# A graph layer on one core: the last two parts of the edge work in finer steps, value sums from a column of ones, the bias in bf16, and sparser K/V tiles

## The chip, the cores and the metric

The kernel runs on one core of a Trainium2 chip. The metric is the device time of one execution in microseconds (us). The engines have short names in the rows below: PE is TensorE, PEld its loading of weights, DVE is VectorE, ACT is ScalarE, POOL is GpSimd and SP is SyncE, which issues DMAs and counts.

## What is computed

N = 3125 nodes with D = 256 features and 50000 weighted edges. The layer normalizes x, adds a graph sum and a linear-attention mix, and then a mixture of 16 experts. The change touches what makes the first sum:

```
xn  = layernorm(x)
h   = xn @ weight_l                                   # x: 3125 x 256
gnn = segment_sum(ew[:, None] * h[src], dst, N) + bias_l + xn @ weight_r + bias_r
q, k, v = xn @ wq.T, layernorm(xn @ wk.T), layernorm(xn @ wv.T)    # per head, 4 heads of 64
kv  = einsum("bhsd,bhse->bhde", k, v) / N
x   = x + gnn + (q @ kv) @ wo.T + bo
x   = x + ffn(layernorm(x))                           # 2 of 16 experts a node, not touched
```

## The kernel before

**Stages.** `edge_stage` takes the first 620 us, `moe_stage` the rest; the change is in the first alone. After a start (normalizing, h = xn @ weight_l written to memory) the edges are worked off in five parts (`PARTS`, columns of 125 edges). While one part is summed, VectorE and TensorE make the table of the next: the slot of each edge in an order by target bucket (25 buckets of 128 nodes), its source row and its weight.

**Steps.** The slots of a part come in groups of 256, two halves of 128. A step (L866, `add_pair`) sums one group into one bucket, so a group that holds edges of two buckets takes two steps: a part with `GROUPS[k]` groups has `PAIRS[k] = GROUPS[k] + 24` steps. The parts have 49, 59, 68, 68 and 73 steps and begin at steps 0, 49, 108, 176 and 244 (`J0`); there are 317 (`JT`).

For each step J:
- GpSimd has fetched the group's source rows from memory, one indirect DMA a half (L343), into a ring of 16 groups; SyncE counts what has landed (`arrived`, L307) and frees the ring (L312 to L314).
- ScalarE makes the spreading matrices of both halves (`spread_weights`, two Square, L412, and two Relu, L415), `LEAD` = 6 steps ahead. Every eighth step it loads eight bucket and group numbers into registers; VectorE and TensorE do the same for themselves (L598, L871).
- TensorE multiplies them with the fetched rows, a 128x256 fp32 matmul a half, into one of three PSUM tiles (L879). It waits for `arrived`, for `spread_made` and for the add of step J-3.
- VectorE adds the PSUM tile to the bucket's rows in `m.Y` (`add`, L604); it does so in its step J+2 (`LATE` = 2).

**Beside the steps.** From step 100, every sixth step, a K/V tile of 128 nodes is worked: `keys` on TensorE (L839), squares on ScalarE (L420), their sums on VectorE (L614), a root (L424), scaling (L619, L621), and `accumulate` on TensorE five steps after the keys (L847 for the products, L848 for the sums of v, L851 for the sums of k). At step `FOLD` = 252 VectorE folds them (L626 to L642), TensorE makes two weight products (L905, L911), and from step 264 on every second step has a `mix` (L858) of one node tile: a bias of three fp32 rows (L860) and two matmuls (L862) into bank 4 or 6 in turn; VectorE adds it three steps later (`add_mix`, L609). A mix waits until the add of the mix before last is done, since it takes the same bank. SyncE loads the first expert weights in the last part. All orders are written out step by step: each engine runs its own program in its own order, with semaphores between them.

Of the kernel before, what the change touches and what calls it, by code (L numbers as in the profile page):

```python
# [8 lines left out]
ALU = mybir.AluOpType  # L9
# [8 lines left out]
P = 128  # L18
N = 3125
D = 256  # L20
# [17 lines left out]
PAIRS = [g + NT - 1 for g in GROUPS]  # L38
# [4 lines left out]
LAST_HALF = [2 - (EP * n <= (2 * g - 1) * P) for n, g in zip(PARTS, GROUPS)]  # L43
GT, JT = sum(GROUPS), sum(PAIRS)
NGM, NPM, CWM = max(GROUPS), max(PAIRS), max(CODES)
# [175 lines left out]
def tile_at(J, first, every):  # L221

    i, r = divmod(J - first, every)
    return i if r == 0 and 0 <= i < NT else None


def edge_stage(nc, m):

    with ExitStack() as ctx:
# [14 lines left out]
        squares, kv = a.cut([2 * D]), a.cut([2 * D])  # L244
# [8 lines left out]
        spread, bits = ph.sb("spread", [RSP, 2, P]), ph.sb("slot_bits", [2, CWM], I32)  # L253
# [3 lines left out]
        fields = fields.rearrange("p (w x h g) -> p w x h g", w=2, x=3, h=2)  # L257
# [8 lines left out]
        bias_rows = ph.sb("bias_rows", [D])  # L266
# [7 lines left out]
                 "kv_used kv_folded mixed_psum mixed_ready weff_psum weff_ready mix_psum mix_added w1_in")  # L274
        s = {n: ph.sem(n) for n in names.split()}
        x_in, h_stored, landed = ph.sems("x_in", TI), ph.sems("h_stored", TB), ph.sems("landed", RING)
        w_total = 16 * 15
# [4 lines left out]
        b_ks, b_vs = m.bank[5][:, D:D + P], m.bank[5][:, D + P:D + P + DC]  # L282
# [5 lines left out]
        def _(sp):  # L288
# [14 lines left out]
            for k in range(PN):  # L303
                for g in range(GROUPS[k]):
# [3 lines left out]
                    if BACK <= G and G - BACK + RING < GT:  # L308
# [3 lines left out]
                        done = sp.value_load(rows[0:1, kb, 2, G - BACK - G0[kb]:G - BACK - G0[kb] + 1], min_val=1, max_val=JT)  # L312
# [34 lines left out]
        def _(act):  # L347
# [14 lines left out]
            for t, of in enumerate((m.bl, m.br, m.bo)):  # L362
                act.dma_start(bias_rows[t:t + 1, :], of.unsqueeze(0)).then_inc(s["w_loaded"], 16)
# [32 lines left out]
            def spread_weights(J):  # L396
                k = max(q for q in range(PN) if J0[q] <= J)
                j = J - J0[k]
# [5 lines left out]
                g = act.snap(place_of[j % 8], min_val=G0[k] + 1, max_val=G0[k] + GROUPS[k])  # L404
                g = act.snap(g - (G0[k] + 1), min_val=0, max_val=GROUPS[k] - 1)
                b = act.snap(bucket_of[j % 8], min_val=0, max_val=NT - 1)
                wait(act, s["paired"], J - RSP + 1)
# [3 lines left out]
                for h in range(2):  # L411
                    A.activation(to(h), numbers, ACT.Square, scale=-1.0, bias=field(0, h)).then_inc(s["act_link"], 1)  # L412
# [1081 lines left out]
```

## Time and profile before

| | us |
|---|---|
| median of 3 runs | 987.81 |
| lowest and highest of them | 987.77, 987.92 |
| the profiled execution | 987.27 |
| its span | 985.4 |
| edge stage, part 2 (264.8 to 382.2) | 117.4 |
| part 3 (382.2 to 503.9) | 121.7 |
| part 4 ahead of the mixes (503.9 to 531.6) | 27.7 |
| part 4 from there on (531.6 to 619.6) | 88.0 |

The span is from the first to the last instruction of the profiled execution. The parts are stretches of it; they begin with TensorE's first pair of a part. The busy time of an engine in a stretch, against its length, tells how near that engine is to setting the pace.

### The profile page before, as it was taken

The page shows a single profiled execution, that of the slowest core. Times are in us where ns is not written, and L with a number is a line of the kernel's source. Part 1 is how long each engine was busy: PE and PEld are TensorE (multiplying, and loading weights), DVE is VectorE, ACT ScalarE, POOL GpSimd, SP SyncE. Part 2 cuts the span into 40 slices and gives each one's busy share as a digit, 9 for nine tenths or more (in the row PEclk, how much of TensorE's full clock was granted, in tenths as well). Part 3 has the DMA queues.
Part 4 walks back from the last instruction along what each step waited for, and adds up shares of the span by engine and source line. Part 5 has one row for each costly group of instructions (what it writes and reads, how often), then busy time and mean ns, then how long its engine had stood idle before and what let it go on. Part 6 is the DMA issues. An engine that isn't in the chain of part 4 may idle for free. (4 is left out here: it accounts for less than half of the span.)

```text
span 985.4 us, 22374 instructions
## 1 busy us (share of the span) xinstructions
PE 849.7 (86%) x5062; PEld 707.1 (72%) x5064; DVE 574.4 (58%) x1863; ACT 665.3 (68%) x1857; POOL 539.3 (55%) x574
## 2 busy tenths in 40 slices
PE   2856877998799989998898999772999999999893
PEld 1744755875588767886677777671999999999782
DVE  5979987998488876885444333675223332222184
ACT  0726779999987899886999886440555555555551
POOL 1437767777677677766777770222355555555200
PEclk9976999999899999999999999655999999999997
DMA  8533333333233233322334671643233334335292
GB/s 272 186 107 99 100 97 103 100 100 108 87 102 94 87 107 104 98 89 90 106 105 149 215 257 46 224 181 125 73 104 108 107 104 111 104 107 104 90 300 81
DMA packets 72735, 121.50 MB, mean 123 GB/s; under 512 B 12917, under 2 KB 50947, under 8 KB 72611
## 3 DMA queue, kind: packets, MB, share of 16 engines
q0 software_dynamic: 26160, 71.47, 23.6%
q1 hardware_dynamic: 43499, 45.39, 15.0%
q10 hardware_dynamic: 2952, 3.20, 1.0%
q8 instruction: 51, 0.84, 0.3%
q14 instruction: 73, 0.60, 0.2%
HBM read 98.60 MB, written 21.42 MB: 122 GB/s over the span
## 5 line engine op out<-in xcount | busy, mean ns | idle before, releaser
L343 POOL DMA_INDIRECT w_all<-h_table,w_all x392 | 384.6, 981 | 154.6 <-issue 108.1
L879 PE MATMUL bank<-w_all,spread 128*128 x1268 | 321.6, 394 | 31.7 <-ACT spread L415 17.5
L879 PEld LDWEIGHTS bank<-w_all,spread 128*128 128x128 f32 x1268 | 234.8, 194 | 91.6 <-issue 62.8
L415 ACT ACTIVATE spread<-spread,w_all 128x128 f32<-128x128 f32 x634 | 274.3, 479 | 0.5 <-ACT spread L412 0.3
L412 ACT ACTIVATE spread<-node_numbers,w_all 128x128 f32 x634 | 216.4, 388 | 48.0 <-PE bank L879 31.1
L604 DVE TENSOR_TENSOR nodes<-nodes,bank 128x256 f32 x317 | 132.4, 418 | 102.2 <-PE bank L879 77.3
L1103 ACT ACTIVATE tile_work<-bank,b_columns 128x128 f32<-128x128 f32 x256 | 73.3, 368 | 112.2 <-PE bank L1216 101.8
L1203 PEld LDWEIGHTS bank<-tile_work,w_now 128*128 128x128 f32 x1024 | 126.0, 194 | 3.4 <-issue 0.2
L1203 PE MATMUL bank<-tile_work,w_now 128*128 128x128 f32 x1024 | 126.5, 277 | 0.1
L1216 PE MATMUL bank<-w_all,tile_work 128*128 x512 | 120.8, 379 | 0.0
L1050 POOL DMA_INDIRECT expert_out<-tile_work,put_row x64 | 62.5, 976 | 106.4 <-DVE tile_work L1396 103.2
L1216 PEld LDWEIGHTS bank<-w_all,tile_work 128*128 128x128 f32 x512 | 92.4, 190 | 10.1 <-issue 0.2
L1378 DVE COPY tile_work<-bank 128x256 f32<-128x256 f32 x64 | 27.2, 425 | 105.7 <-PE bank L1194 105.6
L1039 POOL DMA_INDIRECT tile_work<-z_rows,take_row x64 | 62.0, 969 | 38.8 <-DVE take_row L1368 19.6
L782 PE MATMUL bank<-column_codes,onehot_row 125*128 125x176 bf16 (+3 forms) x800 | 74.2, 241 | 9.0 <-DVE onehot_row L566 9.0
L782 PEld LDWEIGHTS bank<-column_codes,onehot_row 125*128 125x128 bf16 x800 | 64.4, 100 | 20.3 <-DVE onehot_row L566 10.5
L1091 ACT COPY w_now<-w_all 128x1024 f32 x64 | 67.6, 1058 | 11.1 <-PE bank L1186 11.0
L1396 DVE TENSOR_TENSOR tile_work<-bank,b_now 128x256 f32<-128x256 f32 x64 | 27.2, 425 | 77.0 <-PE bank L1216 75.7
L566 DVE TENSOR_TENSOR onehot_row<-w_all 125x512 bf16<-125x512 bf16 x200 | 71.4, 424 | 0.0
L560 DVE TENSOR_TENSOR column_codes<-onehot_group,w_all 125x440 bf16<-125x440 bf16 (+3 forms) x160 | 52.6, 374 | 1.4
L839 PE MATMUL bank<-w_all 128*128 128x512 f32 x100 | 47.5, 596 | 0.1
L1032 POOL DMA_DIRECT2D z_rows<-normed_nodes x25 | 13.5, 543 | 57.9 <-ACT normed_nodes L1072 57.4
(209 smaller groups left out, 918.7 us busy)
## 6 DMA issues: line engine op xcount, KB each, us to landing
w_all<-in_L_ffn_w_dram SPq DMA_DIRECT2D x32, 512.0 KB, 8.9
b_now<-in_L_ffn_b_dram SPq DMA_DIRECT2D x64, 128.0 KB, 2.9
h_table<-w_all SPq DMA_DIRECT2D x25, 256.0 KB, 2.1
w_all<-h_table,w_all POOLq DMA_INDIRECT x392
w_all<-expert_out SPq DMA_DIRECT2D x24, 256.0 KB, 4.4
z_rows<-normed_nodes POOLq DMA_DIRECT2D x25, 128.0 KB, 5.0
out_dram<-w_all SPq DMA_DIRECT2D x24, 128.0 KB, 3.2
nodes<-in_x_dram SPq DMA_DIRECT2D x4, 640.0 KB, 15.9
```

The lines of the kernel that those rows point to most:

```text
L343: G.indirect_dma_start(m.fetched[:, g_all % RING, h, :], None, m.h_table, bass.IndirectOffsetOnAxis(ap=index[:, k % 2, g, h:h + 1], axis=0 ...
L412: A.activation(to(h), numbers, ACT.Square, scale=-1.0, bias=field(0, h)).then_inc(s["act_link"], 1)
L415: A.activation(to(h), to(h), ACT.Relu, scale=field(2, h), bias=field(1, h)).then_inc(s["spread_made"], 1)
L566: last = V.tensor_tensor(rowhot[e, B % 2, x, :, :], iota2[e, 0:256, :], rows_at[:, x:x + 1, :].to_broadcast([EP, 256, 2]), ALU.is_equal)
L604: V.tensor_tensor(tile, tile, pair_tile[J % 3].unsqueeze(1), ALU.add).then_inc(s["added"], 1)
L782: last = T.matmul(place_bank[h][:, 0:CODES[k]], rowhot[e, B % 2, n // 2, h * P:(h + 1) * P, n % 2], cols[:, n // 2, :, n % 2], start=False ...
L879: last = T.matmul(pair_tile[J % 3], spread[:, J % RSP, h, :], m.fetched[:, bass.ds(at, 1), h, :].rearrange("p a d -> p (a d)"), start=(h = ...
L1050: G.indirect_dma_start(m.expert_out, bass.IndirectOffsetOnAxis(ap=put_i[:, j:j + 1], axis=0), y[:, j % YR, :], None).then_inc(put[j % YR], 16)
L1091: A.copy(w1_now[:, j % 2:j % 2 + 1, :, :].rearrange("p a c f -> p a (c f)"), m.w1_sb[:, bass.ds(expert_of(j), 1), :, :].rearrange("p a c f ...
L1103: last = A.activation(hT[:, j % 2, f * P:(f + 1) * P], b_hT[j % 2][:, f * P:(f + 1) * P], ACT.Relu, bias=b1_cols[:, bass.ds(expert * FC + ...
L1203: last = T.matmul(b_hT[j % 2][:, f * P:(f + 1) * P], w1_now[:, j % 2, c, f * P:(f + 1) * P], zT[:, j % 2, c * P:(c + 1) * P], start=(c == ...
L1216: last = T.matmul(b_y[j % 2][:, 0:D], hT[:, j % 2, f * P:(f + 1) * P], m.w2_sb[:, bass.ds(expert, 1), f, :].rearrange("p a f -> p (a f)"), ...
```

## The change

- **Finer steps in parts 3 and 4** (`FINE`). A step there works one unit of 128 slots, not a group of 256: 88 and 98 units, so 112 and 122 steps (68 and 73 before). All halves worked in steps go from 634 to 586, all steps from 317 to 410; the parts begin at steps 0, 49, 108, 176 and 288. ScalarE makes the matrices of two fine steps together.
- **K/V tiles** every seventh coarse or ninth fine step, in place of every sixth (`KV_AT`). The folding moves from step 252 to 303, the first mix from 264 to 323; the mixes still stand every second step. What stands a number of steps behind something else is doubled in the fine parts, so a mix is added six steps after it was made (`MIX_LATE`, 3 before).
- **Sums of v** come from a column of ones that stands beside the keys (129 columns in place of 128), and the two one-column matmuls of a tile (L848) go.
- **The bias** is split in three bf16 parts (`split_bias`, seven small operations on VectorE two steps ahead of the folding), which stand in rows 0 to 2, 32 to 34 and 64 to 66; one bf16 matmul over 67 rows adds it. Nine DMAs in place of three bring the rows, behind a memset.

```diff
+LAST_HALF = [2 - (EP * n <= (2 * g - 1) * P) for n, g in zip(PARTS, GROUPS)]
+FINE = (0, 0, 0, 1, 1)
+UNITS = [2 * (g - 1) + half if fine else g for g, half, fine in zip(GROUPS, LAST_HALF, FINE)]
+PAIRS = [u + NT - 1 for u in UNITS]
...
+PART_OF = [k for k in range(PN) for _ in range(PAIRS[k])]
+STEP_OF = [J for J in range(JT) for _ in range(1 if FINE[PART_OF[J]] else 2)]
+HALVES = list(itertools.accumulate(1 if FINE[k] else 2 for k in PART_OF))
...
-KV_FIRST, KV_EVERY = J0[2] - 8, 6
-FOLD = KV_FIRST + KV_EVERY * NT + 2
-MIX_FIRST, MIX_EVERY = FOLD + 12, 2
-W1_FIRST = FOLD - J0[PN - 1] + 14
-assert MIX_FIRST + MIX_EVERY * (NT - 1) + 3 < JT
+SLOW = [2 if FINE[k] else 1 for k in PART_OF]
+
+
+def kv_steps():
+
+    at, J = [], J0[2] - 8
+    for _ in range(NT):
+        at.append(J)
+        J += 9 if FINE[PART_OF[J]] else 7
+    return at, J
+
+
+KV_AT, FOLD = kv_steps()
+KEYS, SQUARE, REDUCE, ROOT, SCALE, GATHER = ({at + (fine if FINE[PART_OF[at]] else coarse): i for i, at in enumerate(KV_AT)}
+                                             for coarse, fine in ((0, 0), (1, 2), (2, 3), (3, 5), (4, 6), (5, 8)))
+LAST_SLOW = SLOW[-1]
+PROJECT, MIXED, WEFF, WEFF_ADD = FOLD + 2 * LAST_SLOW, FOLD + 4 * LAST_SLOW, FOLD + 6 * LAST_SLOW, FOLD + 9 * LAST_SLOW
+MIX_FIRST, MIX_EVERY, MIX_LATE = FOLD + 10 * LAST_SLOW, 2, 3 * LAST_SLOW
+MIX, MIX_ADD = {}, {}
+for i in range(NT):
+    MIX[MIX_FIRST + MIX_EVERY * i], MIX_ADD[MIX_FIRST + MIX_EVERY * i + MIX_LATE] = i, i
+W1_FIRST = (WEFF_ADD + 3 - J0[PN - 1]) // LAST_SLOW + 3
+assert max(MIX_ADD) < JT and FOLD >= J0[PN - 1] and W1_FIRST < GROUPS[PN - 1] - 10
...
-        squares, kv = a.cut([2 * D]), a.cut([2 * D])
+        squares, kv = a.cut([2 * D]), a.cut([2 * DC, P + 1])
...
-            for t, of in enumerate((m.bl, m.br, m.bo)):
-                act.dma_start(bias_rows[t:t + 1, :], of.unsqueeze(0)).then_inc(s["w_loaded"], 16)
+            act.wait_ge(s["bias_zero"], 1)
+            for at in (0, 32, 64):
+                for t, of in enumerate((m.bl, m.br, m.bo)):
+                    act.dma_start(bias_rows[at + t:at + t + 1, :], of.unsqueeze(0)).then_inc(s["w_loaded"], 16)
...
+            def spread_weights(made):
+
+                k, j = PART_OF[STEP_OF[made]], STEP_OF[made] - J0[PART_OF[STEP_OF[made]]]
+                steps = range(j, min(j + 2, PAIRS[k])) if FINE[k] else (j,)
+                some = []
+                for step in steps:
+                    numbers, field = read_numbers(k, step)
+                    some += [(numbers, field, h) for h in ((0,) if FINE[k] else (0, 1))]
+                wait(act, s["paired"], STEP_OF[made + len(some) - 1 - 2 * RSP] + 1 if made + len(some) > 2 * RSP else 0)
+                to = lambda n: spread[:, (made + n) % (2 * RSP):(made + n) % (2 * RSP) + 1, :]
+                for n, (numbers, field, h) in enumerate(some):
+                    A.activation(to(n), numbers, ACT.Square, scale=-1.0, bias=field(0, h)).then_inc(s["act_link"], 1)
+                for n, (numbers, field, h) in enumerate(some):
+                    act.wait_ge(s["act_link"], made + n + 1)
+                    A.activation(to(n), to(n), ACT.Relu, scale=field(2, h), bias=field(1, h)).then_inc(s["spread_made"], 1)
+                return made + len(some)
...
+            def split_bias():
+
+                dve.wait_ge(s["w_loaded"], w_total)
+                c.link(V.tensor_copy(bias_parts[:, :], bias_rows[:, :]))
+                for at in (32, 64):
+                    x = slice(at, at + 32)
+                    c.link(V.tensor_tensor(bias_rows[x, :], bias_rows[x, :], bias_parts[x, :], ALU.subtract))
+                    last = V.tensor_copy(bias_parts[x, :], bias_rows[x, :])
+                    if at == 64:
+                        c.link(last)
+                        c.link(V.tensor_tensor(bias_rows[x, :], bias_rows[x, :], bias_parts[x, :], ALU.subtract))
+                        last = V.tensor_copy(bias_parts[x, :], bias_rows[x, :])
+                    c.link(last)
+                dve.sem_inc(s["bias_split"], 1)
...
+                    if J == FOLD - 2:
+                        split_bias()
                     if J == FOLD:
...
-                    if (i := tile_at(J, MIX_FIRST + 3, MIX_EVERY)) is not None:
-                        add_mix(i, J - LATE + 1)
-                        mixes = i + 1
+                    if J in MIX_ADD:
+                        add_mix(MIX_ADD[J], J - LATE + 1)
+                        mixes = MIX_ADD[J] + 1
...
                 for x in range(DC):
-                    v = kv[0:rows_in, D + x * P:D + (x + 1) * P]
-                    T.matmul(b_acc[:, x * P:(x + 1) * P], v, kv[0:rows_in, x * P:(x + 1) * P], start=False, stop=False)
-                    T.matmul(b_vs[:, x:x + 1], v, ones[0:rows_in, 0:1], start=False, stop=False)
+                    T.matmul(b_sums[:, x, :], kv[0:rows_in, DC + x, 0:P], kv[0:rows_in, x, :], start=False, stop=False)
...
             def mix(i):
                 wait(pe, s["mix_added"], i - 1)
-                T.matmul(b_mix[i % 2][:, 0:D], ones[0:3, :], bias_rows[0:3, :], start=True, stop=False)
+                T.matmul(b_mix[i % 2][:, 0:D], ones_low[0:67, :], bias_parts[0:67, :], start=True, stop=False)
...
-                arrivals = pe.snap(arrive[j % 8], min_val=1, max_val=GT)
-                at = pe.snap((arrivals + (RING - 1)) & (RING - 1), min_val=0, max_val=RING - 1)
+                if FINE[k]:
+                    units = pe.snap(arrive[j % 8], min_val=2, max_val=2 * GT + 1)
+                    at = pe.snap((units + (2 * RING - 2)) & (2 * RING - 1), min_val=0, max_val=2 * RING - 1)
+                    arrivals = pe.snap(units >> 1, min_val=1, max_val=GT)
+                else:
+                    arrivals = pe.snap(arrive[j % 8], min_val=1, max_val=GT)
+                    at = pe.snap((arrivals + (RING - 1)) & (RING - 1), min_val=0, max_val=RING - 1)
 
                 pe.wait_ge(s["arrived"], pe.snap(arrivals & 511, min_val=1, max_val=GT))
-                pe.wait_ge(s["spread_made"], 2 * (J + 1))
+                pe.wait_ge(s["spread_made"], HALVES[J])
                 wait(pe, s["added"], J - 2)
-                for h in range(2):
-                    last = T.matmul(pair_tile[J % 3], spread[:, J % RSP, h, :],
-                                    m.fetched[:, bass.ds(at, 1), h, :].rearrange("p a d -> p (a d)"), start=(h == 0), stop=(h == 1))
+                if FINE[k]:
+                    last = T.matmul(pair_tile[J % 3], spread[:, (HALVES[J] - 1) % (2 * RSP), :],
+                                    m.fetched.rearrange("p a h d -> p (a h) d")[:, bass.ds(at, 1), :].rearrange("p a d -> p (a d)"),
+                                    start=True, stop=True)
+                else:
+                    for h in range(2):
+                        last = T.matmul(pair_tile[J % 3], spread[:, (HALVES[J] - 2 + h) % (2 * RSP), :],
+                                        m.fetched[:, bass.ds(at, 1), h, :].rearrange("p a d -> p (a d)"), start=(h == 0), stop=(h == 1))
...
-                    if (i := tile_at(J, MIX_FIRST, MIX_EVERY)) is not None:
-                        if i == 0:
+                    if J in MIX:
+                        if MIX[J] == 0:
                             pe.wait_ge(s["weff_ready"], 1)
-                        mix(i)
+                            pe.wait_ge(s["bias_split"], 1)
```

TensorE around the third mix, before: L879 are the halves of the pairs (steps 267 and 268, into banks 0 and 1), L860 and L862 the mix of node tile 2 into bank 4.

```order
L879 MATMUL bank0<-w2_all,spread 128x256
L879 ISA
L879 MATMUL bank0<-w2_all,spread 128x256
L871 TENSOR_LOAD pair_rows
L875 REGISTER_ALU
L879 REGISTER_ALU [waits edge_added,edge_spread_made,edge_arrived]
L879 REGISTER_ALU
L879 ISA
L879 MATMUL bank1<-w2_all,spread 128x256
L879 ISA
L879 MATMUL bank1<-w2_all,spread 128x256
L860 MATMUL bank4<-bias_rows,edge_constants 128x256 [waits edge_mix_added]
```

And now, the pairs of steps 326 and 327 (L935, banks 7 and 0) and the same mix (L911, L913):

```order
L935 MATMUL bank7<-w2_all,spread 128x256
L924 ISA
L931 REGISTER_ALU
L935 REGISTER_ALU [waits edge_added,edge_spread_made,edge_arrived]
L935 REGISTER_ALU
L935 ISA
L935 MATMUL bank0<-w2_all,spread 128x256
L911 MATMUL bank4<-bias_parts,ones_low 128x256 [waits edge_mix_added]
L913 MATMUL bank4<-mixed_weight,w2_all 128x256 x2
```

A pair is one matmul now; the mix of tile 2 stands behind the pair of step 327, in bank 0, where it stood behind that of step 268, in bank 1.

VectorE around the add of the first mix (bank 4), before: L604 are the node adds, the last ahead of it that of step 265 (bank 1).

```order
L604 TENSOR_TENSOR nodes<-nodes,bank0 128x256
L604 ISA [waits edge_added,edge_paired]
L604 TENSOR_TENSOR nodes<-nodes,bank1 128x256
L609 TENSOR_TENSOR nodes<-nodes,bank4 128x256 [waits edge_added,edge_mix_psum]
L604 ISA [waits edge_mix_added,edge_added,edge_paired]
```

And now (L637 the node adds, L642 the add of the mix); the last node add ahead of it is that of step 327, in bank 0:

```order
L637 ISA [waits edge_added,edge_paired]
L637 TENSOR_TENSOR nodes<-nodes,bank7 128x256
L637 ISA [waits edge_added,edge_paired]
L637 TENSOR_TENSOR nodes<-nodes,bank0 128x256
L642 TENSOR_TENSOR nodes<-nodes,bank4 128x256 [waits edge_added,edge_mix_psum]
L631 TENSOR_LOAD pair_rows [waits edge_tabled]
L637 ISA [waits edge_mix_added,edge_added,edge_paired]
```

The add of the first mix stood behind the node add of the step one after that mix (265, the mix at 264); now it stands behind that of the fourth step after it (327, the mix at 323).

## Rows read from the trace of the kernel before

**Rows 1.** Windows by part: length; busy us (instructions) of PE, PEld, DVE, ACT, POOL; PEclk; DMA.
```profile
264.80:382.20 117.40, 113.91 (x701) 90.07 (x699) 93.96 (x274) 100.35 (x291) 85.05 (x87) 0.99 0.33 98
382.20:503.90 121.70, 115.06 (x713) 91.03 (x713) 80.55 (x217) 102.34 (x299) 86.64 (x89) 1.00 0.32 97
503.90:531.60 27.70, 23.52 (x115) 19.53 (x115) 13.66 (x39) 26.02 (x76) 21.00 (x23) 1.00 0.35 107
531.60:619.60 88.00, 88.00 (x363) 64.31 (x361) 32.87 (x78) 68.38 (x196) 44.61 (x48) 1.00 0.52 169
```
**Rows 2.** Timeline of PE in the mixes: start, us, engine, line, operation, count [idle before].
```profile
546.17 0.69 PE L860 MATMUL bank<-bias_rows,edge_constants 3*128 3x256 f32 x2
546.80 1.13 PE L862 MATMUL bank<-mixed_weight,w_all 128*128 128x256 f32 x4
547.77 1.89 PE L879 MATMUL bank<-w_all,spread 128*128 x8
549.59 0.69 PE L860 MATMUL bank<-bias_rows,edge_constants 3*128 3x256 f32 x2
```
**Rows 3.** Groups by line, 531.6 to 619.6: count | busy, mean ns | idle before <-releasers.
```profile
L604 DVE TENSOR_TENSOR nodes<-nodes,bank 128x256 f32 x53 | 22.3, 421 | 52.1 <-PE bank L879 44.1 <-DVE nodes L609 7.8 <-DVE nodes L604 0.2
```
**Rows 4.** The page's costliest groups, whole span: count | busy, mean ns | idle before.
```profile
L343 POOL DMA_INDIRECT w_all<-h_table,w_all x392 | 384.6, 981 | 154.6 <-issue 108.1
```
**Rows 5.** Timeline of ACT and its queue, 10 to 22 us.
```profile
14.80 0.27 ACTq L363 DMA_DIRECT2D bias_rows<-in_L_mix_bo_dram  x1
...
19.06 0.30 ACT L367 ACTIVATE w_all<-w_all,eps_x 128x5 f32<-128x5 f32 x1 [2.67 <-DVE w_all L456]
```
**Rows 6.** Timeline of PE in part 3: a K/V tile's accumulation, and keys.
```profile
406.80 0.38 PE L847 MATMUL bank<-w_all 128*128 128x128 f32 x2
407.02 0.28 PE L848 MATMUL bank<-edge_constants,w_all 128*128 128x1 f32 x2
407.16 0.47 PE L847 MATMUL bank<-w_all 128*128 128x128 f32 x2
...
408.06 1.13 PE L879 MATMUL bank<-w_all,spread 128*128 x4
...
409.92 1.90 PE L839 MATMUL bank<-w_all 128*128 128x512 f32 x4
```
**Rows 7.** Timeline of DVE in part 4, 505 to 521 us.
```profile
511.53 0.69 DVE L621 SCALAR_TENSOR_TENSOR w_all<-bank,kv_scale 128x512 f32<-128x512 f32 x1 [0.25 <-DVE kv_scale L619]
...
520.91 0.42 DVE L604 TENSOR_TENSOR nodes<-nodes,bank 128x256 f32 x1 [0.21 <-DVE nodes L604]
```
**Rows 8.** Timeline of ACT in part 1: first Squares of two coarse steps following each other.
```profile
179.95 0.69 ACT L412 ACTIVATE spread<-node_numbers,w_all 128x128 f32 x2 [0.70 <-issue]
...
181.32 0.68 ACT L412 ACTIVATE spread<-node_numbers,w_all 128x128 f32 x2
```
**Rows 9.** Groups by line on DVE, part 3 (382.2 to 503.9).
```profile
L614 DVE TENSOR_REDUCE kv_sum<-w_all 128x8 f32<-128x512 f32 x11 | 7.5, 685 | 15.7 <-ACT w_all L420 15.7
```
**Rows 10.** Timeline of PE in part 4, 503 to 533 us.
```profile
512.27 0.48 PE L847 MATMUL bank<-w_all 53*128 53x128 f32 x2 [1.25 <-DVE w_all L621]
...
520.25 1.13 PE L879 MATMUL bank<-w_all,spread 128*128 x4 [2.77 <-DVE nodes L604]
...
532.53 0.69 PE L860 MATMUL bank<-bias_rows,edge_constants 3*128 3x256 f32 x2
```
**Rows 11.** Timeline of DVE in the mixes, 546 to 550.5 us.
```profile
548.94 0.42 DVE L604 TENSOR_TENSOR nodes<-nodes,bank 128x256 f32 x1 [1.45 <-PE bank L879]
549.47 0.42 DVE L609 TENSOR_TENSOR nodes<-nodes,bank 128x256 f32<-128x256 f32 x1
```
**Rows 12.** Timeline of PE behind the last mix.
```profile
616.00 3.62 PE L879 MATMUL bank<-w_all,spread 128*128 x16
```
**Rows 13.** Windows in part 1: columns as in rows 1.
```profile
153.80:157.20 3.40, 1.86 (x9) 1.33 (x8) 2.86 (x5) 3.04 (x10) 2.49 (x4) 1.00 0.33 99
252.80:256.20 3.40, 0.00 (x0) 0.00 (x0) 0.92 (x2) 3.08 (x10) 2.71 (x3) 0.50 0.38 116
```

More of the change, by code:

```diff
@@ L394, in _, with read_numbers @@
             bucket_of, place_of = numbers_of[0:8], numbers_of[8:16]
-            def spread_weights(J):
-                k = max(q for q in range(PN) if J0[q] <= J)
-                j = J - J0[k]
+            def read_numbers(k, j):
                 if j == 0:
@@ L410, in spread_weights @@
-                to = lambda h: spread[:, J % RSP, h:h + 1, :]
-                for h in range(2):
-                    A.activation(to(h), numbers, ACT.Square, scale=-1.0, bias=field(0, h)).then_inc(s["act_link"], 1)
-                for h in range(2):
-                    act.wait_ge(s["act_link"], 2 * J + h + 1)
-                    A.activation(to(h), to(h), ACT.Relu, scale=field(2, h), bias=field(1, h)).then_inc(s["spread_made"], 1)
+                if FINE[k]:
+                    u = act.snap(place_of[j % 8], min_val=2 * G0[k] + 2, max_val=2 * G0[k] + UNITS[k] + 1)
+                    u = act.snap(u - (2 * G0[k] + 2), min_val=0, max_val=UNITS[k] - 1)
+                    field = lambda x, h: unit_fields[:, k % 2, x, bass.ds(u, 1)]
+                else:
+                    u = act.snap(place_of[j % 8], min_val=G0[k] + 1, max_val=G0[k] + GROUPS[k])
+                    u = act.snap(u - (G0[k] + 1), min_val=0, max_val=GROUPS[k] - 1)
+                    field = lambda x, h: fields[:, k % 2, x, h, bass.ds(u, 1)]
@@ L426, in _ @@
             act.wait_ge(s["numbers"], 16)
-            for J in range(LEAD):
-                spread_weights(J)
-            for J in range(JT):
-                if J + LEAD < JT:
-                    spread_weights(J + LEAD)
-                if (i := tile_at(J, KV_FIRST + 1, KV_EVERY)) is not None:
-                    square(i)
-                if (i := tile_at(J, KV_FIRST + 3, KV_EVERY)) is not None:
-                    kv_root(i)
-                if J == FOLD + 4:
+            made = 0
+            for J in range(-1, JT):
+                while made < min(len(STEP_OF), 2 * LEAD + (HALVES[J] if J >= 0 else 0)):
+                    made = spread_weights(made)
+                if J in SQUARE:
+                    square(SQUARE[J])
+                if J in ROOT:
+                    kv_root(ROOT[J])
+                if J == MIXED:
                     act.wait_ge(s["mixed_psum"], 1)
@@ L897, in _ @@
                         turn_rows(k + 2)
-                    if (i := tile_at(J, KV_FIRST, KV_EVERY)) is not None:
-                        keys(i)
-                    if (i := tile_at(J, KV_FIRST + 5, KV_EVERY)) is not None:
-                        accumulate(i)
-                    if J == FOLD + 2:
+                    if J in KEYS:
+                        keys(KEYS[J])
+                    if J in GATHER:
+                        accumulate(GATHER[J])
+                    if J == PROJECT:
                         pe.wait_ge(s["kv_folded"], 1)
@@ L906, in _ @@
                         last.then_inc(s["mixed_psum"], 1)
-                    if J == FOLD + 6:
+                    if J == WEFF:
                         pe.wait_ge(s["mixed_ready"], 1)
```

62 lines of the change are left out of this document (30 added, 32 removed).

## The prediction, made before the changed kernel had run

> **What bounds the kernel now.** I read the table of windows first, cut at the starts of the edge stage's parts 0 to 4 and of the mix phase [rows 1]. In part 2 (264.8 to 382.2) TensorE is busy 113.91 of 117.40 us and in part 3 115.06 of 121.70, so both are nearly TensorE's, with ScalarE at 100 to 102 us as the next. Between 531.6 and 619.6 TensorE is busy for the whole 88.00 us: nothing can be won there except by giving it less to do. The timeline of TensorE in that phase shows its period [rows 2]: three-row bias 0.63 us (546.17 to 546.80), node matmuls 0.97, two pairs 1.82 (four slot halves, about 0.45 each), and the next bias starts 3.42 us after the last. VectorE idles there, 52.1 us ahead of its node adds, most of it for TensorE [rows 3]. GpSimd issues a fetch of a half every (384.6 + 108.1) / 392 = 1.26 us when its ring is free [rows 4]: 98 halves of the last part take 123 us, but it runs ahead through the ring and is not the last to arrive there. The expert stage from 620 us on is not touched, so its time stands.
>
> **The change part by part.** *Start.* Nine bias DMAs of 0.27 us stand in ScalarE's queue in place of three: 6 x 0.27 = 1.6 us. Behind them the first root waits 2.67 us for VectorE's statistics [rows 5], which hides them; without that cover they would cost up to 1.6 us. The three memsets stand on VectorE ahead of a wait for the edge numbers. Cost 0.
>
> *Part 2: K/V tiles thinner, sums by a column.* At every seventh step in place of the sixth, part 2 has 9.7 tiles where it had 11.3. A tile is 1.90 us of keys and 1.26 us of accumulation (406.80 to 408.06) [rows 6], so 1.6 tiles are 5.0 us; the two one-column matmuls that go are 0.14 us each (407.02 to 407.16), 0.3 a tile, over 9.7 tiles 2.7 us. If TensorE paced all of the part that would be -7.7 us; where ScalarE's spreading is late instead (TensorE's 3.5 idle us are in the second half), nothing. Bounds -7.7 and 0; I take -5, since TensorE is busy 97% of the part. A column more on the two matmuls is one in 129, at no cost that I count.
>
> *Part 3: 88 units and 112 steps in place of 45 groups and 68.* TensorE and ScalarE work per half and get a little less. VectorE adds once a step, so it has 44 adds more at 0.42 us: 80.55 [rows 1] + 18.5 = 99 us, 100 with the 0.7 tile more that now falls here. An add right behind another add waits 0.21 us for it, 0.63 from add to add [rows 7]; by the order of the new kernel 64 of the 112 stand so: +13.4, 113. A register load comes every eighth step, 14 in place of 9; ScalarE's shows as 0.70 us of issue [rows 8], and for VectorE I bound the 14 by 0 and 9.8 us and take 3, as most pass behind a wait: 116. Of the 15.7 us in which VectorE waits for the squares of a tile [rows 9] I keep 9, since the square is queued behind spreading on ScalarE as before but VectorE comes to it later: 125 us, +3.5 against 121.7. Here VectorE takes the bound over from TensorE. From below the part is held by the 89 fetches x 1.26 = 112 us (-9.7), from above by all of the 15.7 (+10).
>
> *A fine step by itself.* The trace of before has none. VectorE's chain of adds allows one in 0.63 us [rows 7]; ScalarE needs half of 1.37 (179.95 to 181.32) and an eighth of 0.70 for the load, 0.77 [rows 8]; TensorE's half is 0.45 [rows 2]. I take 0.70, in the middle of 0.63 and 0.77: the spreading is queued 12 halves ahead, so a short stretch can run at VectorE's pace. A coarse step in the last part was 0.91 on TensorE. So two fine steps are 1.40 where one coarse step was 0.91: finer units save work only where a group was cut by bucket borders, and here 73 steps become 122.
>
> *Part 4 ahead of the mixes.* Before, from 503.9 to the first bias at 532.53 there are 20 steps in 28.6 us: 20 x 0.91 = 18.2, and 10.4 for the last tiles, the wait of 2.77 behind the folding, and the two weight products [rows 10]. After, the first mix stands at the part's 36th step: 35 x 0.70 = 24.5, the same 10.4, and some 1.5 for the splitting of the bias on VectorE, which stands ahead of the folding and has adds behind it: 36.4, **+7.8** (0.63 and no splitting: +3.9; 0.77 and twice the splitting: +11.8).
>
> *The mixes.* The bias in one bf16 pass frees TensorE: no row shows such a matmul, and I put it at 0.2 us against the 0.63 of the fp32 one, the nearest row (bounds 0.1 and 0.6, which move the period by -0.1 and +0.4), and a step's pair is now one half. TensorE alone would need 1.17 + 2 x 0.45 = 2.07 us a period. But look at the order. Before, the add of mix i stood behind a node add three steps older than the pair ahead of mix i+2, which takes the same bank (of two); it was done long before that mix came up. Now MIX_LATE is 6: VectorE adds mix i in step 329+2i, behind the node add of step 327+2i; and TensorE's mix i+2 stands in step 327+2i, right behind that very pair, and waits for the add of mix i. So each mix from 2 to 24 (23 of them) waits for a chain in a ring: pair, node add, mix add, mix, pair. Its length: from a coarse pair's start to its node add 1.17 us (547.77 to 548.94), less 0.45 for the half that is gone, 0.72; the second pair is 0.45 later, but its add cannot start before the first's add plus 0.63, so 1.35 from the first pair's start; then node add to mix add 0.53 (548.94 to 549.47) and the mix add 0.42 [rows 11]; from VectorE's end to TensorE's start 0.05 (511.53 + 0.69 to 512.27) [rows 7, 10]; mix 1.17. Sum 3.52, so **3.55 us** with rounding, more than before's 3.42, though TensorE is busy for only 2.07 of it. From mix 0 to the pair behind mix 24: 2.07 + 23 x 3.55 + 1.17 = 84.9, before 616.00 - 532.53 = 83.5 [rows 10, 12]: **+1.4** (a period of 3.3 to 3.9: -4.3 to +9.5). Behind the waiting mix stand all of TensorE's pairs; ScalarE and the ring then wait for those.
>
> *Behind the mixes.* Before, four pairs were left, 3.6 us from 616.00 [rows 12]. Now the last mix stands at step 371 of 410, and 38 fine steps remain: 38 x 0.70 = 26.6, **+23.0** (0.63: +20.3; 0.77: +25.7). The mixes advance two steps a period as before, but the part has 49 steps more, so what used to run beside them runs behind them.
>
> A rule of the Trainium skill ("Perfetto Trace Analysis", Optimizing Tensor Performance, Matmuls) says that independent groups of matmuls should rotate through different PSUM banks so that the evacuation of one overlaps the next. The new kernel does rotate, between two banks; by the rule taken alone the mixes would run at TensorE's own pace, which is the second rival below, and before's phase agrees with it (88.00 of 88.00 us busy). I hold that the late add undoes it.
>
> *Sum.* The profiled execution took 987.27 us (span 985.4 and 1.9 around it): -5 + 3.5 + 7.8 + 1.4 + 23.0 = +30.7, so 1018.0; the median of the runs is 0.54 higher: **1018.5**.
>
> **The rivals.** *The clock falls in the mix phase.* With the ring TensorE is busy 2.07 of 3.55 us. In the trace a granted clock of 0.50 (1.2 GHz of the two levels) is seen where TensorE stood still [rows 13]; in a window with 1.86 of 3.40 busy it was 1.00 [rows 13], which speaks against. At the half clock pairs, mix and the start of the add double: 0.9 + 1.2 + 0.53 + 0.42 + 0.05 + 2.34 = 5.4 a period, and 23 x 1.9 = 43 us more, half of it if the clock comes and goes: 1040 to 1061. The skill's page "TensorE: Matmul & The Clock Gate", Loop structure matters more than you think, says that it is the loop nest that keeps matmuls warm and that a long wait between them lets TensorE go cold; by it this case would be the likelier one, by the window with 1.86 it is not.
>
> *The other side: the ring isn't closed.* If the mixes ran at TensorE's 2.07 us, as two banks would allow with an add that comes soon enough, 23 x 1.48 = 34 us go: **984.5**, faster than before. The point from which this decides is a period of 3.55 - 30.7 / 23 = 2.2 us. For it speaks that before's mixes wait for nothing; against it that the order puts the add behind a pair that stands ahead of the waiting mix.
>
> *Fine steps run at VectorE's best.* 0.63 a step takes 73 x 0.07 = 5 us from part 4, and part 3 held only by its fetches 9.7 + 3.5 less: about 1005. *Fine steps are dearer*, as register loads come twice as often for the same slots and each engine's queue is longer: 0.77 and part 3 at +10 give 1018.5 + 5 + 6.5 = 1030, up to 1036.
>
> **How the numbers follow.** The forecast has 0.62, the clock 0.14, cheap steps 0.10, dear steps 0.08, the open ring 0.06. The range, 1003 to 1042, holds the forecast with the bounds of its terms, the cheap and the dear steps and the edge of the clock's case; it leaves out the open ring and most of the clock's. A measurement of this kernel can tell about 0.2% (2 us) from no change. Only the open ring and a little of the cheap steps end lower than that: faster 0.05, the same 0.03, slower 0.92.
>
> **What would show it.** In the mix phase TensorE's bias matmul must show an idle time of 1.3 to 1.6 us ahead of it, with VectorE's mix add as releaser, and a period near 3.55; idle 0.0 and a period near 2.1 would be the open ring; a PEclk below 0.9 there is the clock's case. Behind the last mix some 27 us of pairs alone, 3.6 before. In part 3 VectorE's busy share must rise from 66% to about 80% and TensorE's fall. In part 2 fewer tiles and a part of 110 to 115 us. If part 4 takes less than 135 us (it took 115.7), the prediction is wrong in its largest term; if it takes 148 and the time is still not 1018, parts 2 or 3 are mis-sized.

## The result, and the profile after

The changed kernel took 1032.69 us in the median of 4 runs (1030.16 to 1033.58), the kernel before 987.87 in its runs beside them: a ratio of 1.0438 (95% interval 1.0403 to 1.0473), slower. The forecast was 1018.5 with a range of 1003 to 1042. The sign, the range and the cause in the mix phase held; the time is 14 us above the forecast, where the prediction had put its rival of dearer steps (1030 to 1036). By stage, from the first pair of a part to the next in the two profiled executions (us):

| stage | before | after | difference | forecast |
|---|---|---|---|---|
| start, parts 0 and 1 | 264.8 | 265.2 | +0.4 | 0 |
| part 2 | 117.4 | 110.8 | -6.6 | -5 |
| part 3 | 121.7 | 138.1 | **+16.4** | +3.5 |
| part 4 ahead of the mixes | 28.7 | 39.6 | +10.9 | +7.8 |
| first mix to the pair behind the last | 83.5 | 82.6 | -0.9 | +1.4 |
| behind the mixes | 3.6 | 28.6 | +25.0 | +23.0 |

The table of windows of the kernel after, cut at part 2, part 3, the stretch ahead of the mixes, the mixes and what is behind them (columns as in rows 1):

```profile
265.20:376.00 110.80, 105.71 (x637) 81.08 (x635) 91.56 (x270) 98.26 (x285) 83.20 (x86) 1.00 0.34 102
376.00:514.10 138.10, 119.61 (x625) 78.86 (x626) 96.32 (x259) 90.36 (x254) 89.11 (x92) 0.95 0.30 88
514.10:553.70 39.60, 31.15 (x115) 18.56 (x114) 24.64 (x66) 27.66 (x79) 26.11 (x28) 0.87 0.31 93
553.70:636.20 82.50, 52.03 (x222) 33.91 (x221) 30.37 (x73) 37.27 (x102) 38.70 (x41) 1.00 0.48 150
636.20:665.00 28.80, 24.90 (x77) 11.21 (x75) 16.44 (x39) 15.50 (x44) 0.00 (x0) 1.00 0.15 56
```

In the mixes TensorE was busy all of the time before [rows 1]; now it is busy 52.03 of 82.50 us, with less work in hardly less time. TensorE's timeline there shows why (as rows 2):

```profile
576.55 0.28 PE L911 MATMUL bank<-bias_parts,ones_low 67*128 67x256 bf16 x1 [1.15 <-DVE nodes L642]
576.67 1.03 PE L913 MATMUL bank<-mixed_weight,w_all 128*128 128x256 f32 x4
577.54 1.03 PE L935 MATMUL bank<-w_all,spread 128*128 x4
579.90 0.28 PE L911 MATMUL bank<-bias_parts,ones_low 67*128 67x256 bf16 x1 [1.34 <-DVE nodes L642]
```

and VectorE's, the same period (as rows 11):

```profile
578.28 0.42 DVE L637 TENSOR_TENSOR nodes<-nodes,bank 128x256 f32 x1 [1.78 <-PE bank L935]
578.90 0.42 DVE L637 TENSOR_TENSOR nodes<-nodes,bank 128x256 f32 x1 [0.20 <-DVE nodes L637]
579.43 0.42 DVE L642 TENSOR_TENSOR nodes<-nodes,bank 128x256 f32<-128x256 f32 x1
```

The ring reads off directly: two pairs from 577.54, their node adds at 578.28 and 578.90, the mix add at 579.43, which ends at 579.85, and at 579.90 the mix that waited for it. The list of waits of TensorE in this stretch has one entry of weight:

```profile
PE bank L911 <- DVE nodes L642: 29.6, 23, 1.4
```

23 times, the count of the prediction. The period is 3.35 us, and 3.8 in every fourth, where the registers are loaded; from mix 2 (558.86) to mix 24 (635.23) it is 3.47 on average, 3.55 forecast.

### The profile page after: what moved, and what is told of

Read it like the earlier page. It is cut to its first block and busy times, and to the rows that moved or that the text cites. A ratio compares the mean times of both kernels' runs of the same rounds, so it can differ in the third digit from the quotient of the medians.

```text
span 1030.8 us, 22727 instructions
## 1 busy us (share of the span) xinstructions
PE 841.1 (82%) x4843; PEld 663.5 (64%) x4843; DVE 613.8 (60%) x1966; ACT 637.8 (62%) x1761; POOL 537.6 (52%) x574
## 5 line engine op out<-in xcount | busy, mean ns | idle before, releaser
L445 ACT ACTIVATE spread<-node_numbers,w_all 128x128 f32 x586 | 200.7, 390 | 108.3 <-PE bank L935 73.7
L637 DVE TENSOR_TENSOR nodes<-nodes,bank 128x256 f32 x410 | 171.7, 419 | 141.4 <-PE bank L935 94.6
L448 ACT ACTIVATE spread<-spread,w_all 128x128 f32<-128x128 f32 x586 | 253.5, 479 | 0.3 <-ACT spread L445 0.2
L940 PE MATMUL bank<-w_all,spread 128*128 x704 | 185.6, 402 | 30.0 <-ACT spread L448 19.6
L940 PEld LDWEIGHTS bank<-w_all,spread 128*128 128x128 f32 x704 | 129.2, 196 | 70.0 <-issue 55.0
L935 PE MATMUL bank<-w_all,spread 128*128 x468 | 148.4, 423 | 30.1 <-DVE nodes L637 13.9
L935 PEld LDWEIGHTS bank<-w_all,spread 128*128 128x128 f32 x468 | 79.1, 196 | 88.7 <-issue 82.6
```

The source lines that it names most:

```text
L445: A.activation(to(n), numbers, ACT.Square, scale=-1.0, bias=field(0, h)).then_inc(s["act_link"], 1)
L448: A.activation(to(n), to(n), ACT.Relu, scale=field(2, h), bias=field(1, h)).then_inc(s["spread_made"], 1)
L637: V.tensor_tensor(tile, tile, pair_tile[J % 3].unsqueeze(1), ALU.add).then_inc(s["added"], 1)
L935: last = T.matmul(pair_tile[J % 3], spread[:, (HALVES[J] - 1) % (2 * RSP), :], m.fetched.rearrange("p a h d -> p (a h) d")[:, bass.ds(at, ...
L940: last = T.matmul(pair_tile[J % 3], spread[:, (HALVES[J] - 2 + h) % (2 * RSP), :], m.fetched[:, bass.ds(at, 1), h, :].rearrange("p a d -> ...
```

## The experiments

Each is compared by its whole time, and by the stages of its profiled execution.

**1. The mix added three steps after it was made.**

```diff
-MIX_FIRST, MIX_EVERY, MIX_LATE = FOLD + 10 * LAST_SLOW, 2, 3 * LAST_SLOW
+MIX_FIRST, MIX_EVERY, MIX_LATE = FOLD + 10 * LAST_SLOW, 2, 3
```

> The change with one number put back: a mix is added three steps after it was made (MIX_LATE 3), not six. Ring theory (mix i+2 waits for the add of mix i, which stands behind the node add of the pair just ahead of that mix): the add then stands behind a node add three steps older, the ring is open, the period falls from 3.47 us (measured: mix 2 at 558.86, mix 24 at 635.23) to between 2.05 (TensorE's work) and 2.4, the stretch from the first mix to the pair behind the last from 82.6 to 51 to 60 us, and the time from 1032.7 to 1001 to 1010; the idle time of VectorE's release ahead of the bias matmul goes. Rival (the period is paced by the fine steps of some engine, or by a slower clock): period 3.2 to 3.5, time 1026 to 1033. Part 3 and the 28 us behind the mixes stay in both.

997.17 us (991.64 to 997.38), 1.0062 of before (1.0044 to 1.0079). The mix stretch is 46.6 us in place of 82.6, a period of 1.9 on average, and TensorE waits for VectorE nowhere in it:

```profile
562.38 0.27 PE L911 MATMUL bank<-bias_parts,ones_low 67*128 67x256 bf16 x1
562.49 1.03 PE L913 MATMUL bank<-mixed_weight,w_all 128*128 128x256 f32 x4
563.35 1.03 PE L935 MATMUL bank<-w_all,spread 128*128 x4
564.22 0.27 PE L911 MATMUL bank<-bias_parts,ones_low 67*128 67x256 bf16 x1
```

One number carries 36 of the change's 45 us. The gain is larger than the expected range had it, since TensorE's own period is 1.84 in these lines, not 2.07: the bias takes 0.11 (562.38 to 562.49), not 0.2, the node matmuls 0.86 (562.49 to 563.35), not 0.97, and two pairs 0.87, not 0.90.

**2. Four banks for the mixes, the late add kept.**

```diff
-        b_mixed, b_weff, b_mix = m.bank[2], m.bank[3], (m.bank[4], m.bank[6])
+        b_mixed, b_weff, b_mix = m.bank[2], m.bank[3], (m.bank[4], m.bank[6], m.bank[5], m.bank[2])
...
-                wait(pe, s["mix_added"], i - 1)
+                wait(pe, s["mix_added"], i - 3)
...
```

> The change with the late add of the mixes kept (six steps), but four PSUM banks for them in turn in place of two, so that mix i+4, not mix i+2, waits for the add of mix i. Ring theory: the pair ahead of mix i+4 is four steps behind the one whose add stands ahead of the add of mix i, so the ring is open and the mix stretch falls from 82.6 us to 46 to 50, as with the add put back (46.6): 993 to 1000. Rival (it is the number of steps between a mix and its add that costs, not the bank: VectorE's order makes the pairs wait): 78 us and more, 1028 to 1033.

996.56 us, 1.0043 of before (1.0027 to 1.0058); the mix stretch is 45.7 us, just under what was expected, and TensorE waits for nothing in it. So the ring needs both, the late add and the return of the bank after two mixes; undoing either opens it. What the Trainium skill ("Perfetto Trace Analysis", Optimizing Tensor Performance, Matmuls) says on rotating banks holds here with four banks (45.7 us), and with two banks only if the add comes soon enough (82.6 us with the late add, 46.6 with the early one).

**3. The two small edits alone:** the column of ones and the bf16 bias, steps of 256 slots everywhere, K/V tiles and mixes at the steps of before.

```diff
-FINE = (0, 0, 0, 1, 1)
+FINE = (0, 0, 0, 0, 0)
...
-        J += 9 if FINE[PART_OF[J]] else 7
-    return at, J
+        J += 6
+    return at, J + 2
...
```

> The two small edits alone: the column of ones and the bf16 bias, with steps of 256 slots in all parts, K/V tiles every sixth step and the mixes at the steps of before. Theory (both save TensorE's time where TensorE sets the pace): the bias matmul 0.11 us (after) for 0.63 in 25 mixes, 12 to 13 us in the mix phase, and the one-column matmuls 0.3 us in 25 tiles, 3 to 7 us in parts 2 and 3: 987.3 falls to 967 to 973. Rival (ScalarE or VectorE takes the bound over at once): 980 to 988.

974.66 us, 0.9829 of before (0.9809 to 0.9849): 1.7% below the kernel before. I had expected 967 to 973, reckoned from 987.3; the runs of before beside these stood at 990.7, and 14 to 20 us were expected where 16.0 were measured. The gain is in the mixes, 83.5 to 66.3 us, 17 where 12 to 13 were expected there; TensorE is still busy throughout, with a period of 2.71 where it was 3.42:

```profile
534.80:601.10 66.30, 66.10 (x318) 55.70 (x317) 30.64 (x73) 62.44 (x184) 41.60 (x44) 1.00 0.68 217
...
561.85 0.27 PE L911 MATMUL bank<-bias_parts,ones_low 67*128 67x256 bf16 x1
561.97 1.03 PE L913 MATMUL bank<-mixed_weight,w_all 128*128 128x256 f32 x4
562.83 1.89 PE L940 MATMUL bank<-w_all,spread 128*128 x8
564.56 0.27 PE L911 MATMUL bank<-bias_parts,ones_low 67*128 67x256 bf16 x1
```

The bias takes 0.12 us where it took 0.63; the node matmuls (0.86 for 0.97) and the pairs (1.73 for 1.82) are a little shorter as well, which I had not counted. Part 2 gains 2.4 us (2.7 counted for the one-column matmuls) and part 3 only 0.4. The stretch ahead of the mixes, where the splitting of the bias now stands, loses 3.4. The 4.2 us more that the change gains in part 2 (110.8 against 115.0) are then the thinner tiles (5.0 counted).

**4. Part 3 back in steps of 256 slots, part 4 fine.**

```diff
-FINE = (0, 0, 0, 1, 1)
+FINE = (0, 0, 0, 0, 1)
```

> The change with part 3 back in steps of 256 slots, part 4 alone fine; the K/V tiles stay at every seventh coarse and ninth fine step. Theory (part 3's 16 us come from its fine steps): part 3 takes 112 to 118 us in place of 138.1, part 4 about 5 more than the 150 of the change, since four tiles fall there in place of two: 1010 to 1018. Rival (part 3 is long because of the K/V tiles in it, 12 and closer together with VectorE's table work, whatever the step): part 3 stays above 125 us and the time above 1022.

1017.56 us, 1.0274 of before (1.0252 to 1.0296). Part 3 takes 112.4 us in place of 138.1, as expected; but not all of these 25.7 us are the fine steps', since part 3 also holds fewer tiles. The keys of a tile are four matmuls, and the groups by line for part 3 count 44 of them before, 52 in the change and 40 here, so 11, 13 and 10 tiles:

```profile
L839 PE MATMUL bank<-w_all 128*128 128x512 f32 x44 | 20.8, 593 | 0.0
L893 PE MATMUL bank<-w_all 128*128 128x512 f32 x52 | 24.5, 593 | 0.0
L893 PE MATMUL bank<-w_all 128*128 128x512 f32 x40 | 18.9, 594 | 0.0
```

The table at run 9 parts the two: 16.4 us are steps and 9.3 are tiles. The gain of 9.3 against before's 121.7 is nearly all tiles too. In the change itself part 3 has more tiles than before, not fewer.

**5 to 7. What makes part 3 long.** A register operation less in TensorE's queue (5), a fourth PSUM tile with VectorE one step further behind (6), and both together (7):

```diff
-                    sp.sem_inc(s["arrived"], 1)
+                    sp.sem_inc(s["arrived"], 2)
...
-                    arrivals = pe.snap(units >> 1, min_val=1, max_val=GT)
+                    arrivals = units
...
```

> The change with arrivals counted in halves, so that TensorE's own program has one register operation less in a fine step (five of its queue's instructions ahead of a matmul become four), and the same matmuls, waits and steps. Theory A (TensorE's fine step is paced by its instruction queue: behind the mixes 0.755 us a step, where two passes of the matmul need 0.43): about 0.1 us less a step, the 28 us behind the last mix become 24 to 25, part 3 falls by 5 to 11 us, 1015 to 1026 in all. Theory B (in part 3 the three PSUM tiles are half the time they were, so bursts of TensorE and VectorE no longer overlap; behind the mixes ScalarE paces at 0.77): no change in part 3 beyond 2 us nor behind the mixes, 1030 to 1033.

```diff
-        pair_tile = [m.bank[b][:, 0:D] for b in (0, 1, 7)]
+        tile_of = [J % 3 if PART_OF[J] != 3 else (J - J0[3]) % 4 for J in range(JT)]
+        taken_by = [max((I for I in range(max(0, J - 8), J) if tile_of[I] == tile_of[J]), default=-1) for J in range(JT)]
+        pair_tile = [m.bank[b][:, 0:D] for b in (0, 1, 7, 6)]
...
-                wait(pe, s["added"], J - 2)
+                wait(pe, s["added"], taken_by[J] + 1)
...
```

> The change with more room in part 3 alone: a fourth PSUM tile for the pairs there (bank 6 is free in that part), and VectorE adding three steps behind, not two, so that TensorE may be four steps ahead of the adds. Part 3 takes 133.6 to 138.1 us in the runs so far, and VectorE waits 24 to 28 us of it for a pair. Theory L (the room is counted in steps, and a step is half as long, so VectorE's and TensorE's long pieces of work no longer cover each other): VectorE's waits for pairs fall below 16 us and part 3 to 118 to 127 us, 1018 to 1024 in all. Theory S (TensorE needs its 112 steps at some 0.7 us of instruction queue beside 33 us of tiles and 18 of table work, about 130): part 3 stays within 3 us of 134 to 138. Behind the mixes and in the mixes nothing changes in either.

> The change with both edits that alone moved part 3 little: arrivals counted in halves (part 3 137.1 us) and a fourth PSUM tile with one step more of lag (134.5). If a shorter queue and more room each uncover the other (two limits in series), part 3 falls to 122 to 129 us, 1012 to 1020 in all. If neither is the limit and it is the tiles' own chain (keys, square, sums, root, scaling, products), part 3 stays at 131 to 135.

(5) took 1031.24 us, with 137.1 in part 3 and 27.8 behind the mixes (28.6); (6) 1029.67, with 134.5 in part 3; (7) 1029.1, with 134.5. The room was not it: VectorE's waits in part 3 only moved, from pairs (after, first line) to the squares of a tile (with the fourth tile, the next two):

```profile
DVE nodes L637 <- PE bank L935: 27.9, 27, 2.6
```

```profile
DVE kv_sum L649 <- ACT w_all L456: 13.3, 7, 2.4
DVE nodes L639 <- PE bank L941: 8.2, 19, 1.7
```

Nor did the shorter queue give what I had expected of it, some 4 us behind the mixes and 5 to 11 in part 3; both moved the right way, by 0.9 and 1.0, and in part 3 executions of one and the same program differ by more (133.6 to 138.1). The step behind the mixes went from 0.753 (28.6 / 38) to 0.731. The operation had been replaced by a shorter one rather than dropped: between two loads of the registers most steps take 0.61 us in this trace, 0.64 in that of the change; a step with a load takes 1.27 and 1.30.

**8. The tile's later links moved back,** on top of both.

```diff
-                                             for coarse, fine in ((0, 0), (1, 2), (2, 3), (3, 5), (4, 6), (5, 8)))
+                                             for coarse, fine in ((0, 0), (1, 2), (2, 5), (3, 6), (4, 7), (5, 9)))
```

> The same with the later links of a K/V tile moved back in the fine parts: the sums five steps behind the keys, not three, the root six, the scaling seven, the products nine (two, one, one and one step later). With the fourth tile VectorE waits 13.3 us of part 3 for ScalarE's squares. If the tiles' chain is what is left, those waits fall below 4 us and part 3 falls by 6 to 12 us against the kernel without this; if TensorE's work sets it, by less than 2.

1034.47 us. VectorE's waits for squares are gone from the list, and part 3 is 132.6, 1.8 us less: the tiles' chain was not it either. VectorE waits for the pairs again (20.3 us); the stretch ahead of the mixes grew by 5 us, as the last tile ends later.

**9. Tiles in part 2 alone.** 14 of the 25 K/V tiles are left out.

```diff
+NK = 11
+KV_AT = KV_AT[0:NK]
...
-                dve.wait_ge(s["kv_used"], NT)
+                dve.wait_ge(s["kv_used"], NK)
...
```

> The change with the 11 K/V tiles of part 2 alone; the 14 tiles of parts 3 and 4 are left out, so the attention's sums lack them. Part 3 then has fine steps and table work only. If TensorE's queue and work simply add up (112 steps at 0.70 to 0.75 and 18 us of table), it takes 96 to 104 us, and a tile costs some 3 us in part 3, its own TensorE time and little more. If tiles and steps hold each other up (waits in both directions), part 3 falls below 95 us, over 3.5 us a tile.

998.89 us; part 3 is 106.7 us long (expected 96 to 104), TensorE busy 90.62 of it:

```profile
376.02:482.67 106.65, 90.62 (x429) 52.06 (x429) 81.48 (x224) 79.30 (x226) 80.01 (x83) 0.98 0.35 103
```

The tiles thus cost 27 to 31 us of part 3 (133.6 to 138.1 with them), 2.2 to 2.6 for each of twelve, a little less than they take of TensorE. Tiles and steps do not hold each other up (it would be below 95 us then), but the plain sum is missed by 3 us.

An account of the whole part was made after the runs. Take of each TensorE record in the trace the time to the start of the next one, waits included, and add up by what the record belongs to (us):

| part 3 | steps | K/V tiles | table | length |
|---|---|---|---|---|
| before, 68 coarse steps | 68.8 | 34.9 | 18.0 | 121.7 |
| run 4, 68 coarse steps | 68.1 | 26.3 | 18.0 | 112.4 |
| the change, 112 fine steps | 84.5 | 35.6 | 18.0 | 138.1 |
| run 1, the same program there | 82.0 | 33.5 | 18.0 | 133.6 |
| run 9, 112 fine steps, no tiles | 87.6 | 0 | 19.0 | 106.7 |

Of the change's 16.4 us in this part the steps are 15.7 and the tiles 0.7.

**10. A longer queue.** Three empty instructions in each fine step of TensorE.

```diff
                 pe.wait_ge(s["spread_made"], HALVES[J])
+                if FINE[k]:
+                    for _ in range(3):
+                        pe.nop(nofuse=True)
```

> The change with three empty instructions more in TensorE's queue ahead of each fine step's matmul, the reverse of counting in halves; matmuls, waits and order are the same. If TensorE's queue is what a fine step costs (0.753 us behind the mixes, of which the matmul is 0.43), three instructions at 0.05 to 0.10 us each lengthen each of the 38 steps behind the mixes to 0.90 to 1.05 us (34 to 40 us in place of 28.6) and part 3 by 15 to 30 us, 1065 to 1090 in all. If VectorE's adds pace the steps (0.63 and its loads, 0.72), the queue has room for one of the three at most: up to 31 us behind the mixes, part 3 longer by under 6 us, and the time below 1045.

1029.88 us, 136.1 in part 3 and 28.5 behind the mixes. These lie in the ranges of the second case, but the trace shows no more queue instructions in a step than that of the change and the same 0.64 us between loads, so the queue did not get longer and the run decides nothing.

**11 and 12. The coarse kernel with VectorE's blocks in pieces.** On the kernel of run 3, the folding in four pieces with node adds between, and the splitting in five, at the end of part 3 (11) or at the start of part 4 (12, shown; in 11 the splitting stands from step FOLD - 14 on).

```diff
...
-                    if J == FOLD - 2:
-                        split_bias()
-                    if J == FOLD:
-                        fold_kv()
+                    if FOLD - 8 <= J < FOLD - 3:
+                        next(splitting)
+                    if FOLD <= J < FOLD + 4:
+                        next(folding)
...
```

> The coarse kernel with the two small edits (974.66, the stretch ahead of the mixes 32.1 us there against 28.7 before), its splitting of the bias spread over five steps of part 3's end and the folding over four steps, with node adds between, and the two weight products one to three steps later to fit. Theory (VectorE's blocks of 2.6 us of splitting and 4.1 of folding stop TensorE, which waits 3.04 us behind the fold and 1.71 for spreading): 27 to 29 us ahead of the mixes, 969 to 972. Rival (TensorE's or ScalarE's work sets that stretch anyway): 973 to 975.

> The coarse kernel with folding in four pieces, as before, but the splitting of the bias in steps 244 to 248 of part 4, not in the last steps of part 3, where part 3 was 2.4 us longer (123.8 against 121.3). If the splitting was what lengthened it, part 3 is at 121 to 122 and the time at 971 to 973; if not, 974 to 976.

975.16 us (0.9821 of before, 0.9808 to 0.9835) and 972.46 (0.9816, 0.9791 to 0.9842). Ahead of the mixes both take 28.9 us, 3.1 less than run 3, as expected of (11); but (11) gave 2.4 back in part 3, in which its clock was granted at 0.97 (0.99 in run 3), and missed its 969 to 972, while (12) is within its range; both gave back 1.2 in the mixes. By whole times neither can be told from run 3.

## Why the prediction was right, and where it missed

**The ring in the mixes** was right in its mechanism, its place, its count of 23 and, to 2%, its period; runs 1 and 2 open it from two sides. That the period came so near is in part luck: the mix took 0.99 us (576.55 to 577.54) and not 1.17, and the loads of the registers, some 0.45 in every fourth period, stood in no term. The other two rivals of that place fell: the granted clock there is 1.00 with TensorE busy 52.03 of 82.50 us, so the clock's case did not come; and the ring is closed, though when opened it gives 36 us, as its rival had it (34). Even so no run with fine steps in part 4 beat before: that rival's 984.5 lacked the miss in part 3.

**Part 3 is the step that failed:** "TensorE and ScalarE work per half and get a little less", and with it "Here VectorE takes the bound over from TensorE". I costed the part by VectorE's sum, 125 us, and let TensorE's fine step go at the 0.45 of its matmul, though I had priced a fine step at 0.70 elsewhere. VectorE did not take the bound over. It was busy 96.32 of 138.10 us, 70% where I had forecast about 80; its adds waited for one another 8.3 us (13.4 counted) and for the squares of a tile not at all (9 counted), but 27.9 us for TensorE's pairs. TensorE's steps took 84.5 us in place of 68.8 (table of run 9) on an engine that was at 95% of the part, and the 13 tiles there gave nothing back: that is the +16.4. The rival of dearer steps had named the reason, loads of the registers twice as often and a longer queue, and its 1030 to 1036 hold the time; I had given it 0.08, and its bound of +10 for part 3 was still too low.

Behind the mixes, where nothing but steps is left, one takes 0.753. On the page TensorE's weight loads have this idle time ahead of them that nothing but issue explains, 0.35 us for each of 234 fine steps:

```profile
L935 PEld LDWEIGHTS bank<-w_all,spread 128*128 128x128 f32 x468 | 79.1, 196 | 88.7 <-issue 82.6
```

Whether TensorE or VectorE sets 0.753 there can be read from VectorE's waits, in the change (first two lines) and in run 5:

```profile
DVE nodes L637 <- PE bank L935: 11.6, 30, 1.8
DVE nodes L637 <- DVE nodes L637: 1.4, 7, 0.2
DVE nodes L637 <- PE bank L936: 9.2, 24, 1.8
DVE nodes L637 <- DVE nodes L637: 3.1, 14, 0.6
```

In the change VectorE's adds wait for a pair 30 times and for one another 7 times, so TensorE sets the pace, with most steps at 0.64 us and every eighth, with a load, at 1.30. In run 5 TensorE's step is at 0.61 and VectorE's adds, 0.62 apart, wait for one another 14 times: the next limit lies right behind, which is why the shorter queue gave so little. In part 3 the make-up is another: TensorE waits there 7.3 us for VectorE's adds and 5.3 for the spreading, while a step behind other matmuls can be short (in the mixes of run 1 two take 0.87 us, 563.35 to 564.22). That its steps come to 0.75 as well is partly chance, and how their 15.7 us divide is not shown.

**The clock** goes with some 4.5 us in part 3, which no term had. The change and runs 1 and 2 are the same there in program; the part took 138.1 us at a mean clock of 0.95 in the change, 137.1 at 0.96 in run 2 and 133.6 at 0.99 in run 1. That the clock is the cause is not shown. Some of the change's low stretches, and a full one between:

```profile
453.00:460.00 7.00, 4.59 (x19) 2.58 (x17) 5.37 (x18) 4.50 (x13) 2.65 (x3) 0.74 0.17 50
460.00:467.00 7.00, 6.85 (x28) 4.75 (x28) 3.02 (x8) 2.54 (x8) 3.01 (x4) 0.77 0.21 65
481.00:488.00 7.00, 6.71 (x28) 4.30 (x26) 2.75 (x7) 4.02 (x12) 3.12 (x4) 0.81 0.20 59
495.00:502.00 7.00, 5.42 (x29) 3.20 (x28) 4.77 (x11) 5.89 (x19) 5.27 (x6) 1.00 0.34 102
...
532.00:538.00 6.00, 3.08 (x6) 1.90 (x7) 4.38 (x15) 1.59 (x6) 2.07 (x3) 0.50 0.24 75
```

**Ahead of the mixes,** +10.9 for +7.8: the splitting was mis-sized. I gave it 1.5 us; its seven operations take VectorE from 526.89 to 529.52, 2.6 us. That is 1.1 of the 3.1 us over the forecast. TensorE stops for VectorE's adds behind the splitting and again behind the folding, and from 532 to 538 the clock is at 0.50 (the last window above); how much of the other 2.0 us is the clock's is not separated:

```profile
530.80 0.69 PE L935 MATMUL bank<-w_all,spread 128*128 x2 [1.34 <-DVE nodes L637]
532.09 1.22 PE L935 MATMUL bank<-w_all,spread 128*128 x2 [0.60 <-issue]
536.14 2.92 PE L935 MATMUL bank<-w_all,spread 128*128 x6 [2.83 <-DVE nodes L637]
```

**Behind the mixes,** +25.0 for +23.0: 38 steps as counted, at 0.753 and not 0.70. **Part 2,** -6.6 for -5: the thinner tiles 4.2 and the one-column matmuls 2.4, both near their full price, so little of the part is paced by anything but TensorE. **The start** cost nothing, as forecast.

The fine steps saved 48 halves and added 93 steps. Without the ring (run 1) the change still takes 0.6% more time than before, and 2.4% more than its own two small edits alone (run 3).

## What to carry to other kernels

When a producer and a consumer each run an order written by hand, count a ring in the rows: what stands ahead of the consumer's add on its engine, and whether that needs a step that stands behind the producer's wait. Scaling every distance with the step ("twice as many steps, so twice the lag") can close such a ring when the work that rotates the buffers keeps its distance in steps. A finer step must be priced on every engine with what a step costs beside its data (registers, waits, loads), the engine that is at 95% first.

## What was not expected of the hardware

A fine step, one fp32 128x256 matmul, takes 0.43 us between the mixes of run 1 (two in 0.87) and 0.753 us where nothing else runs, while the coarse step with two such matmuls takes 0.91: some 40% of the fine step alone is not matmul. Executions of the same program in part 3 differed by 4.5 us, with granted clocks of 0.95 and 0.99. TensorE's waits of 1.34, 0.60 and 2.83 us within 7 us stand beside a window at 0.50, whereas a wait of 1.34 us in every period of 3.35 in the mixes left it at 1.00.
